# An S4D front stage: both left tables multiplied on TensorE, three of eight row products on GpSimd, even exponentials kept in PSUM

## The edit

TensorE multiplies `lt[:, 0]` and `lt[:, 1]` each with the row and sums them in PSUM; GpSimd's additions are gone. GpSimd makes the row products 1, 3 and 5 instead, VectorE the other five, and the exponentials of even rows are written back into the PSUM pair that they are read from. The q products stand ahead of the weights, left products, sum and rows are in another order, and `total` is split into a high and a low part, so that the mean is two single-pass matmuls of 128 columns of weights in place of eight. The results and picks use other PSUM banks, only two rates run ahead, and the counts of fills are other ones. The host puts the -1/1024 table of the groups behind the `steps` array and no longer in `head`.

```diff
@@ -38,7 +38,8 @@
...
 STEP_COLS = BANK + P
-HEAD_COLS = NQ + 3 + 2 * NSTATE + S4 + SEQ // S4
+NG = SEQ // S4
+HEAD_COLS = NQ + 3 + 2 * NSTATE + S4

...
@@ -46,11 +47,13 @@
...
 QPARTS, LEFTS = 2, 4
+LEFT_COUNT = (3, 4, 6, 8)
 TURN_BEFORE = 6
 NMAG = 3
-RATES_AHEAD = 4
+POOL_ROWS = (1, 3, 5)
+DVE_ROWS = tuple(k for k in range(NCHK) if k not in POOL_ROWS)
 EARLY_SPLITS = 2
-WARM = (12, 8, 6, 3, 3, 3, 2, 6)
+WARM = (12, 17, 3, 3, 3, 7, 2, 6)
 GAP = 5824
...
@@ -139,13 +142,14 @@
...
     plus, minus = sb("plus", [P, STEP_COLS], F32R), sb("minus", [P, STEP_COLS], F32R)
-    magic = sb("magic", [P, P], F32R)
+    magic = sb("magic", [P, P + NG], F32R)
     turns, rates = sb("turns", [P, NQ, 2, N], F32R), sb("rates", [P, NQ, 2, N], F32R)
...
     terms = sb("terms", [P, 3, BPC, N])
-    total, total_by = sb("total", [P, BPC]), sb("total_by", [P, S4, BPC, NA])
+    total, total_parts = sb("total", [P, BPC]), sb("total_parts", [P, 2, BPC], F32R)
+    total_by = sb("total_by", [P, 2, S4, BPC, NA], F32R)

...
@@ -153,7 +157,7 @@
...
         decays, freqs, bre_bim = ss("decays", [P, NQ + 1, N]), ss("freqs", [P, NQ + 1, N]), ss("bre_bim", [P, 2, N])
-        steps = ss("steps", [P, STEP_COLS + P])
+        steps = ss("steps", [P, STEP_COLS + P + NG])
         coef = ss("coef", [P, 2, BPC, N])
...
@@ -176,7 +180,8 @@
...
     turn_ps = res_ps[1]
-    pick_ps = pair_ps[2]
+    result_ps = [res_ps[0][:], pair_ps[2][:, 1, :]]
+    pick_ps = [pair_ps[2][:, 0, :], res_ps[1][:]]

...
@@ -191,8 +196,9 @@
...
     qsc_ready, q_swapped = sem("qsc_ready"), [sem(f"q_swapped{i}") for i in range(QPARTS)]
-    left_parts, lt_ready = sem("left_parts"), sem("lt_ready")
-    row_ready = sem("row_ready")
+    left_parts = sem("left_parts")
+    row_dve, row_pool = sem("row_dve"), sem("row_pool")
+    total_step = sem("total_step")
     chunk_done, h_read, picked = sem("chunk_done"), sem("h_read"), sem("picked")
...
@@ -200,7 +206,7 @@
...
         by_four = head[:, NQ + 3 + 2 * N:NQ + 3 + 2 * N + S4]
-        by_group = head[:, NQ + 3 + 2 * N + S4:HEAD_COLS]
+        by_group = magic[:, P:P + NG]
         br, bi = bre_bim[:, 0], bre_bim[:, 1]
...
@@ -241,12 +247,21 @@
...

+        def mag_of(k):
+            return rate_pair(k)[:].rearrange("q z x -> q (z x)") if k % 2 == 0 else mag[:, k // 2 % NMAG]
+
+        def wait_row(eng, k):
+            if k in POOL_ROWS:
+                eng.wait_ge(row_pool, POOL_ROWS.index(k) + 1)
+            else:
+                eng.wait_ge(row_dve, DVE_ROWS.index(k) + 1)
+
         def first_x(x, k):
...
         def picked_x(k):
-            return pick_ps[:, k % 2, 0:CS * CA // 2].rearrange("q (s c a) -> q a c s", c=BPC, a=ND)
+            return pick_ps[k % 2][:, 0:CS * CA // 2].rearrange("q (s c a) -> q a c s", c=BPC, a=ND)

...
@@ -399,6 +414,10 @@
...

+            dve.wait_ge(job_read, Q_JOB + 2)
+            for i in range(QPARTS):
+                v.tensor_tensor(qsc[:, 0, q_rows(i)], qsc[:, 0, q_rows(i)], qmag[:, q_rows(i)], ALU.mult).then_inc(qsc_ready, 1)
+
             dve.wait_ge(small_sin, 3)
...
@@ -420,9 +439,6 @@
...

-            dve.wait_ge(job_read, Q_JOB + 2)
-            for i in range(QPARTS):
-                v.tensor_tensor(qsc[:, 0, q_rows(i)], qsc[:, 0, q_rows(i)], qmag[:, q_rows(i)], ALU.mult).then_inc(qsc_ready, 1)
             dve.wait_ge(qsc_ready, QPARTS)
...
@@ -432,32 +448,46 @@
...

-            dve.wait_ge(w_turned, 1)
-            left(0, 0)
-            left(0, 1)
-            left(0, 2)
-            left(1, 0)
-            dve.wait_ge(terms_ready, 1)
-            link(v.reduce_sum(total[:], terms[:, 2], mybir.AxisListType.X))
-            v.tensor_tensor(total_by[:], by_four.unsqueeze(2).unsqueeze(3).broadcast_to([P, S4, BPC, NA]),
-                            total[:].unsqueeze(1).unsqueeze(3).broadcast_to([P, S4, BPC, NA]), ALU.mult).then_inc(total_ready, 1)
-            left(1, 1)
-            left(0, 3)
-            left(1, 2)
-            left(1, 3)
+            def row(k):
+                dve.wait_ge(job_read, MAG_JOB + k + 1)
+                v.tensor_tensor(waves[:, k], mag_of(k), waves[:, k], ALU.mult).then_inc(row_dve, 1)

...

-            for k in range(NCHK):
-                dve.wait_ge(job_read, MAG_JOB + k + 1)
-                v.tensor_tensor(waves[:, k], mag[:, k % NMAG], waves[:, k], ALU.mult).then_inc(row_ready, 1)
-                if k >= 2:
-                    x_low(k - 2)
-            x_low(NCHK - 2)
-            x_low(NCHK - 1)
+            dve.wait_ge(w_turned, 1)
+            left(0, 0)
+            left(0, 1)
+            left(1, 0)
+            dve.wait_ge(terms_ready, 1)
+            v.reduce_sum(total[:], terms[:, 2], mybir.AxisListType.X).then_inc(total_step, 1)
+            left(1, 1)
+            dve.wait_ge(total_step, 1)
+            v.tensor_copy(total_parts[:, 0], total[:]).then_inc(total_step, 1)
+            row(0)
+            dve.wait_ge(total_step, 2)
+            v.tensor_tensor(total_parts[:, 1], total[:], total_parts[:, 0].bitcast(F32), ALU.subtract).then_inc(total_step, 1)
+            left(0, 2)
+            dve.wait_ge(total_step, 3)
+            for i in range(2):
+                last = v.tensor_tensor(total_by[:, i], by_four.unsqueeze(2).unsqueeze(3).broadcast_to([P, S4, BPC, NA]),
+                                       total_parts[:, i].bitcast(F32).unsqueeze(1).unsqueeze(3)
+                                       .broadcast_to([P, S4, BPC, NA]), ALU.mult)
+            last.then_inc(total_ready, 1)
+            left(1, 2)
+            row(2)
+            left(0, 3)
+            left(1, 3)
+            row(4)
+            x_low(0)
+            x_low(1)
+            row(6)
+            x_low(2)
+            row(7)
+            for k in range(3, NCHK):
+                x_low(k)

...
@@ -514,11 +544,10 @@
...

-            order = {0: 4, 1: 5, 2: 7, 3: 8}
-            for j in range(LEFTS):
-                pool.wait_ge(left_parts, order[j])
-                g.tensor_tensor(lt[:, 0, part(j)], lt[:, 0, part(j)], lt[:, 1, part(j)], ALU.add).then_inc(lt_ready, 1)
-            pool.wait_ge(total_ready, 1)
+            for k in POOL_ROWS:
+                pool.wait_ge(job_read, MAG_JOB + k + 1)
+                g.tensor_tensor(waves[:, k], mag_of(k), waves[:, k], ALU.mult).then_inc(row_pool, 1)
+            pool.wait_ge(total_step, 1)
             g.tensor_scalar(kept.mean[:], total[:], 1.0 / D, None, ALU.mult).then_inc(kept.mean_kept, 1)
...
@@ -562,13 +591,13 @@
...
                 act.wait_ge(job_ready, MAG_JOB + k + 1)
-                if k >= NMAG:
-                    act.wait_ge(row_ready, k - NMAG + 1)
-                a(mag[:, k % NMAG], rate_pair(k)[:].rearrange("q z x -> q (z x)"), ACT.Exp).then_inc(job_read, 1)
+                if k % 2 and k // 2 >= NMAG:
+                    wait_row(act, k - 2 * NMAG)
+                a(mag_of(k), rate_pair(k)[:].rearrange("q z x -> q (z x)"), ACT.Exp).then_inc(job_read, 1)

...
                 act.wait_ge(chunk_done, k + 1)
-                a(hx[:, k], res_ps[k % 2][:, 0:CG * NP], ACT.Copy).then_inc(h_read, 1)
+                a(hx[:, k], result_ps[k % 2][:, 0:CG * NP], ACT.Copy).then_inc(h_read, 1)

...
@@ -616,10 +645,10 @@
...
                 for j in range(4):
-                    mm(bank(n, j), magic[tile(j)], plus[tile(j), cols_p], start=True, stop=False)
+                    mm(bank(n, j), magic[tile(j), 0:P], plus[tile(j), cols_p], start=True, stop=False)
                 passes(plus, False)
                 for j in range(4):
-                    mm(bank(n, j), magic[tile(j)], minus[tile(j), cols_p], start=False, stop=False)
+                    mm(bank(n, j), magic[tile(j), 0:P], minus[tile(j), cols_p], start=False, stop=False)
                 passes(minus, True)
...
@@ -658,7 +687,12 @@
...

-                pe.wait_ge(job_read, ROW_JOB + NCHK - 1 if k < 2 else MAG_JOB + k - 1)
+                if k < 2:
+                    pe.wait_ge(job_read, ROW_JOB + NCHK - 2 + k)
+                elif k % 2:
+                    pe.wait_ge(job_read, MAG_JOB + k - 1)
+                else:
+                    wait_row(pe, k - 2)
                 for z in range(2):
...
@@ -674,21 +708,23 @@
...
                 pe.wait_ge(total_ready, 1)
-                pe.wait_ge(lt_ready, k * LEFTS // NCHK + 1)
-                pe.wait_ge(row_ready, k + 1)
+                pe.wait_ge(left_parts, LEFT_COUNT[k * LEFTS // NCHK])
+                wait_row(pe, k)
                 if k >= 2:
                     pe.wait_ge(h_read, k - 1)
+                elif k == 1:
+                    pe.wait_ge(job_read, ROW_JOB + NCHK)
                 group = by_group[:, k * CG:(k + 1) * CG].unsqueeze(2).broadcast_to([P, CG, NP])
-                for s4 in range(S4):
-                    ca = slice(s4 * CA, (s4 + 1) * CA)
-                    mm(res_ps[k % 2][ca, 0:CG * NP], total_by[:, s4].rearrange("q c a -> q (c a)"), group,
-                       start=True, stop=False)
+                for i in range(2):
```

(34 more changed lines are left out.)

## The program it belongs to

```python
def reference(...):
    dtA = A * dt[:, None]                       # 128 positions x 64 states
    Cc = Bc[None] * Cc * (exp(dtA) - 1) / A     # Cc from x: (16, 128, 64)
    V = exp(dtA[:, :, None] * arange(1024))
    h = 2 * einsum('chn,hnl->chl', Cc, V).real  # (16, 128, 1024)
    h = h + attention(layernorm(h))             # 32 heads of 128, 8 kv heads
    h = h + ffn(layernorm(h))                   # 1024x1024 plus 16 experts of rank 16
```

## The kernel as it stood

| | us |
|---|---|
| median of 3 runs (366.78 to 367.32) | 367.08 |
| the profiled execution's own time | 369.98 |
| span of its slowest core (cores 362.0 to 368.2) | 368.2 |
| PE busy in that span | 344.5 (94%) |
| DVE, ACT, POOL busy | 251.6, 210.7, 87.0 |

### One profiled run, no edit

One profiled execution on the slowest core, in us unless ns is written; L12 is line 12 of the kernel. 1 busy time (PEld: TensorE's weight loads), 2 busy tenths in 40 slices (PEclk: granted clock), 3 DMA queues, 4 the chain that ended last, 5 costly groups with the idle time before them and its releaser, 6 DMA issues.

```text
span 368.2 us, 6466 instructions; the slowest of 8 cores (362.0 to 368.2 us)
## 1 busy us (share of the span) xinstructions
PE 344.5 (94%) x2522; PEld 301.5 (82%) x2522; DVE 251.6 (68%) x394; ACT 210.7 (57%) x401; POOL 87.0 (24%) x96
## 2 busy tenths in 40 slices
PE   6797498999999999999999999999999999879996
PEld 6553376889899899899899989989989987658984
DVE  6769864847678658838837847847856867986413
ACT  3666276256677638737828728737755758625310
POOL 1724705000223013013105103203301311362000
PEclk9789599999999999999999999999999999998888
DMA  7950037597535743653663573563473425753003
GB/s 148 298 150 0 16 76 124 126 306 262 183 115 156 213 147 120 212 134 125 194 191 114 174 228 116 159 205 105 162 228 117 147 99 163 220 173 114 2 0 114
DMA packets 20526, 54.64 MB, mean 148 GB/s; under 512 B 6288, under 2 KB 7696, under 8 KB 20368
## 3 DMA queue, kind: packets, MB, share of 16 engines
q1 hardware_dynamic: 20496, 54.23, 49.4%
HBM read 51.08 MB, written 2.10 MB: 144 GB/s over the span
## 4 chain that ended last, share of the span: by engine, by line
PE 84%; DVE 11%; DMA 1%; ACT 1%; issue 1%; SPq 0%; POOL 0%; DVEq 0%
PE acc L897 12%; PE acc L895 12%; PE acc L896 12%; PE proj L897 11%; PE proj L895 11%; PE proj L896 11%; PE score L1012 4%; DVE lt L433 2%; DVE waves L456 2%; PE turn L1021 2%; DMA freqs<-in_freqs 1%; PE pair L704 1%; PE turn L895 1%; PE turn L897 1%; PE res L716 1%; PE turn L896 1%
## 5 line engine op out<-in xcount | busy, mean ns | idle before, releaser
L1240 DVE TENSOR_TENSOR wl<-raw,wh 128x1024 fp32r<-128x1024 f32 x88 | 108.3, 1247 | 22.3 <-ACT wh L1097 22.1
L1097 ACT ACTIVATE wh<-raw 128x1024 fp32r<-128x1024 f32 x90 | 93.3, 1056 | 33.6 <-PE acc L897 20.6
L895 PE MATMUL proj<-xh,wh 128*128 128x256 f32 x336 | 97.2, 289 | 0.0
L897 PE MATMUL proj<-xh,wl 128*128 128x256 f32 x336 | 95.0, 283 | 0.0
L896 PE MATMUL proj<-xl,wh 128*128 128x256 f32 x336 | 94.9, 282 | 0.0
L896 PEld LDWEIGHTS proj<-xl,wh 128*128 128x128 f32 x336 | 63.9, 190 | 0.4
L895 PEld LDWEIGHTS proj<-xh,wh 128*128 128x128 f32 x336 | 63.8, 190 | 0.4
L897 PEld LDWEIGHTS proj<-xh,wl 128*128 128x128 f32 x336 | 63.7, 190 | 0.0
L1146 ACT ACTIVATE prob<-prob,stat 128x128 f32<-128x128 f32 x64 | 25.0, 391 | 53.9 <-DVE stat L1321 53.9
L858 POOL TENSOR_TENSOR rot<-rot,sin_by 128x256 f32<-128x256 f32 x40 | 32.2, 806 | 77.6 <-ACT rot L1140 77.5
L895 PE MATMUL acc<-wh,oh 128*128 128x512 f32 x128 | 50.3, 393 | 0.0
(11 more groups left out here) (202 smaller groups left out, 503.3 us busy)
## 6 DMA issues: line engine op xcount, KB each, us to landing
raw<-in_stream SPq DMA_DIRECT2D x92, 512.0 KB, 4.5
qsc<-qsc SPq DMA_DIRECT2D x4, 256.0 KB, 4.1
h_rows<-hx SPq DMA_DIRECT2D x8, 128.0 KB, 3.4
h<-h_rows SPq DMA_DIRECT2D x8, 128.0 KB, 3.9
out<-h SPq DMA_DIRECT2D x3, 256.0 KB, 2.1
bias<-in_bias SPq DMA_DIRECT2D x1, 512.0 KB, 5.6
steps<-in_steps SPq DMA_DIRECT2D x1, 384.0 KB, 5.2
out<-h SPq DMA_DIRECT2D x2, 128.0 KB, 2.0
```

The lines of the kernel that those rows point to most:

```text
L895: mm(out, wah, bh, start=start, stop=False)
L897: return mm(out, wal, bh, start=False, stop=stop)
L1097: nc.scalar.activation(dst, src, ACT.Copy).then_inc(done, 1)
L1240: v.tensor_tensor(dst, src, hi.bitcast(F32), ALU.subtract).then_inc(done, 1)
```

## A guess before measuring

VectorE sets the front part's pace from 26.5 us: first result 7 us earlier, loop 22 instead of 20.3 us, end near 56 instead of 61.3; the TensorE-bound rest moves up as a block: 361.8 us, range 358.5 to 364.8.

## Timing with the edit

About level: a run takes 0.42% less time than it did.

The changed kernel takes 365.76 us (median of 6 runs, 364.38 to 366.21) against 367.08 us before (6 runs, 366.78 to 367.32). The ratio is 0.9958, 95% interval 0.9939 to 0.9977. It is faster, by 1.3 us, a quarter of what was forecast. (In some executions, whatever the kernel, some of the cores run at a lower granted clock and take up to 37 us longer; all times and ratios here leave those out.)

The account below looks back on a forecast made before the run.

Parts of the forecast that it names:

- the 22 us for the eight chunks: Chunk loop at the front part's end: 22 us instead of 20.3, so the part ends near 56 instead of 61.3 us.
- VectorE's path to the first result: Front part: row 0 no longer waits for all eight left products; first result near 34 instead of 41 us, gaining 7 us.
- The one wait behind a GpSimd row: Before the first result: `total_by` probably waits once for a GpSimd row; no separate size given.
- The left products 2 us earlier: Before the left products: halving six fills (2.93 us) and moving q products ahead of weights starts them near 24.5, not 26.5 us.
- About even per chunk at full clock: TensorE in each chunk: 32 instructions (0.45 us) become 64, eight full-precision mean instructions become two single-pass ones; about even.
- The start at the low clock: Start of the chunk loop: TensorE still begins at the low clock, after a shorter pause; no separate size given.
- The rival for a slower result: Chunk-by-chunk handshakes stretch the loop and the last 37 us' lower clock lasts longer on the slowest cores: 368.5 us; slower 0.05.

## Review

### Why the direction was right and the size wrong

The forecast was 361.8 us, 5.3 us less than before; measured were 365.76 us, 1.3 us less, with ratio 0.9958 (0.9939 to 0.9977).

**The main cause of what is missing.** The step that failed is the 22 us for the eight chunks of the loop that makes `h`: it held TensorE's work, its low clock and waits for GpSimd, and no wait for instructions. Up to the fills at its end the loop took 23.2 us on the mean of the cores and 24.5 and 24.8 us on the two worst. In the changed kernel TensorE runs 84 matmuls (168 instructions) a chunk in 2.5 us, where it ran 58 before in 2.1 us, and it stops in the loop because its next instructions have not come: pauses of up to 2.07 us, 252 instructions apart, 0.4 to 3.5 us a core, 2.0 us on average, none before. Each of the 16 pauses ended 1.2 to 1.6 us after a 16 KB block of instructions had been transferred. With the stores and loads of `h` taken out of the loop and TensorE's instructions unchanged, the loop took 21.4 us, no core paused more than 0.45 us, and the kernel took 362.9 us (ratio 0.9880, 0.9853 to 0.9907). So it is the transfers of `h` (2759 packets under 512 bytes from 46 to 60 us, none with them taken out) that delay the instructions: with them a block's transfer started later and took longer. That the packets are small was not varied by itself. That the time is that of the slowest of 8 cores makes it worse: the core that paused most, 3.5 us, was the slowest one. Its first values matmul, which ends the stage, came at 61.2 us, where the forecast had 57.6 (56 and the 1.6 us of the last six fills) and the core that paused least had 57.9; 1.0 us of this is that its clock fell to 0.50 behind the last pause. Of the 4.0 us that are missing, taking the transfers out gives back 2.9, a part of it because no core then has a short stretch at 0.50 late in the kernel; the remaining 1.1 us is not explained by a run.

**VectorE's path to the first result: right but for one wait.** Four left products, the sum, one row and one left product were to bring the first result near 34 us instead of 41; it came at 34.24 us on the profiled core, and 5.9 us earlier than before on the mean of the cores (34.2 against 40.2). The one wait behind a GpSimd row was forecast for `total_by` and came one step earlier, on a subtraction of 128x2 elements that took 2.20 us. The Trainium skill ("SBUF — State Buffer", section "SBUF: two separate sides") says that VectorE operations with two SBUF inputs and GpSimd operations that read SBUF lock a shared port pair for a whole instruction. The trace agrees: the subtraction, with both inputs in SBUF, started behind GpSimd's 2.34 us row and ended with it, and in the kernel before four left products, which read PSUM, took 4.6 us beside GpSimd's additions, 1.15 us each, as they do alone.

**The left products 2 us earlier: right in time, wrong in cause, so in part luck.** They start at 23.9 us on the mean instead of 25.9. The forecast gave this to halving the six fills behind the q turns and to moving the q products ahead of the weights. With the q products alone put back behind the weights, the left products still start at 23.0 to 24.3 us and the time is the same (ratio 0.9944, 0.9919 to 0.9968). What differs is the clock from 13 to 20 us: 0.54 to 1.00 by core before, 1.00 on all cores after. With the two old fill counts and the old order back, one core is at 0.54 again and starts its left products at 26.1 us, 2.3 us after a core at 1.00, and the cores at 1.00 start at 23.8 and 24.1 us in spite of six fills. So it is the clock, and what holds it is most likely the 17 fills that keep TensorE busy up to the q turns; they were put back together with the six, not alone, and the forecast did not price them.

**"About even per chunk at full clock": wrong.** The forecast let two cheaper mean instructions pay for 32 more products. The products went from 0.45 to 1.03 us, the mean matmuls from 0.57 only to 0.42 us: 0.43 us more a chunk, 3.4 us over eight. The forecast allowed 1.7 us more for the loop. Without pauses its 22 us would still have been close, by luck: the loop took 22.0 us on the core with least pauses and 21.4 us with the transfers of `h` away, because 2.8 us of waits for VectorE went away and the stretch at the low clock shrank from 10.3 us to 3.4 or 6.8 us.

**The start at the low clock: right, but its link to the work was not seen.** TensorE pauses 3.2 us before the loop (5.8 before the change); its clock falls to 0.50 (1.2 GHz) at 32.8 to 35.5 us and is at 1.00 (2.4 GHz) again by 41 us. With the second table's products left out it had no pause and half the products, and yet reached the values stage at 59.9 us on the mean instead of 59.1, because it stayed at 0.50 until 55 to 58 us. So on the mean core the doubled products cost nothing: the clock gives back what they add. On the slowest core they do cost, by the pauses: with one table the kernel took 364.66 us instead of 365.76, the slowest core 362.8 us instead of 363.7.

**The rival for a slower result** (handshakes between the chunks and a longer low clock late in the kernel) did not come: in the loop TensorE waited for no other engine on any core, and the rest after the first values matmul takes 302.3 us, against 301.5 to 302.9 us on six cores before. A short stretch at 0.50 between 321 and 330 us still makes the difference between cores in it: four cores with it take 302.6 to 303.2 us, the slowest among them, and four without it 301.6 to 301.9.

### What to carry to other kernels

Where short instructions follow one another fast, count instructions per us beside work: here 168 in 2.5 us made TensorE wait for its instruction stream while many small transfers ran; 168 in 2.5 us without those transfers hardly did, and 110 in 2.6 us with them did not. Such a wait shows as "issue" in the middle of a group that waits for nothing, at equal distances in instructions, and ends shortly after a packet of the instruction queue. When the metric is the slowest core, read every core, since a stall that differs from core to core counts at its worst.

### What was not expected of the hardware

- The same 252-instruction distance on each core, but 0.4 to 3.5 us of pauses by core, in one execution of one program. Taking the transfers away left 0 to 0.45 us.
- TensorE stayed at 1.2 GHz for 20 to 24 us, on one core with its busy time at 100% for 21 us, on chunks of 52 narrow matmuls; with three wide matmuls added to each chunk three cores rose by 41 us and five at 45 to 47. What decides when a core rises stays open.
- A 128x2 subtraction took 2.20 us, and before the change a 128x128 multiplication 2.36 us, each ending within 0.2 us of a GpSimd instruction.
